# Projection stage: tokens and statistics by pairs of chunks, four banks for the transposes, loops written out

## Chip, cores and metric

One core of a Trainium2 chip. The metric is the device time of the whole kernel in microseconds (us), all stages together. A program for one core is timed several times; the profile shows one execution of it.

## What is computed

Layer norm of the tokens, then attention with relative positions and a mixture of eight experts on the same normalised tokens, and their gated product added to the input.

```python
xn = layernorm(x)                                   # x: (2, 2048, 256) fp32
q, k, v = xn @ Wq.T + bq, xn @ Wk.T + bk, xn @ Wv.T + bv   # 16 heads of 16
scores = (q @ k.T + q @ rel_k[idx]) / sqrt(16)      # idx: clipped distance, 257 rows
w = softmax(scores)
s = (w @ v + w @ rel_v[idx]) @ Wo.T + bo
e = argmax(xn @ Wg + bg)                            # one of 8 experts for a token
g = silu(gelu(xn @ W1[e]) @ W2[e])
out = x + s * g
```

## The kernel before

The kernel has three stages, each a block of its own with a barrier at its end: `project`, `attend` and `experts`. Only `project` concerns us. The 4096 tokens are 32 tiles of 128; four tiles are a chunk of 512 tokens (`CT`), there are eight chunks and four pairs of them (`PAIRS`).

For each chunk the five engines do the following.

- VectorE: `normalise` subtracts mean and scales, a tile at a time, into `xn` (two halves, alternating by chunk).
- TensorE: `turn` transposes the four tiles into the PSUM banks `tp` (two of them, tile k into bank k % 2); ScalarE's own `turn` copies each bank to `xT`. TensorE then makes queries and keys in four groups of 128 features (`queries_keys`, banks `pq`, two), and values with the router's logits for each tile (`values`, banks `pv`, two).
- ScalarE: `bias` copies each query/key group twice, as fp32 (`qf`) and as its first bf16 term; `second` copies the second term. VectorE makes the rests between them: `first_rests` (qf minus first term), `third_terms` (the rest minus second term). Queries and keys are kept so as three bf16 terms each.
- VectorE: `values` adds the bias to values and logits, which frees `pv`. `products` is `first_rests`, `third_terms` and `values` in this order.
- SyncE stores `xn` (`rows_out`) and the query terms (`stacks_out`), GpSimd the key terms.

The statistics come ahead of that: `variance` reads the tiles (`bn_stats`) and makes mean and variance in a few small steps, ScalarE takes the root (`root`), `inverse` makes and refines the reciprocal. SyncE loads tokens in two pieces, the first eight tiles (`x_first`), and after the weights the other 24 (`x_rest`). VectorE's program begins: statistics of 8 tiles, normalise chunks 0 and 1, statistics of 24 tiles, `products` of chunk 0, inverse of the 24, `relative_keys` (the relative key table split in three terms), and then a loop over pairs 1 to 3 with, for c0 = 2, 4, 6: normalise(c0), products(c0 - 1), normalise(c0 + 1), products(c0). TensorE's loop is queries_keys(c0 - 1), turn(c0), values(c0 - 1), queries_keys(c0), turn(c0 + 1), values(c0). ScalarE's is turn(c0), the last second term of c0 - 1, bias(c0), turn(c0 + 1), the last second term of c0, bias(c0 + 1). These are loops of the machine, with registers for addresses and for the semaphore values that are waited for. Every engine runs its own program in order, and all order between them is by semaphores written out by hand.

When all values are done, the router's counts and positions follow (two matmuls into the bank `pr`, some 50 small VectorE steps), and the block ends at the profile's 153.7 us. Attention starts there with loads of what the stage stored.

Of the kernel before, what the change touches and what calls it, by code (L numbers as in the profile page):

```python
# [5 lines left out]
F32 = mybir.dt.float32  # L6
# [6 lines left out]
P = 128  # L13
# [5 lines left out]
DC = D // P  # L19
# [65 lines left out]
def project(nc, io, dram, con, lg_all, pos_i, expert_i):  # L85
# [11 lines left out]
    FIRST, REST = slice(0, QT), slice(QT, TILES)  # L97
    STACK_COUNT = 16 * 2 * TERMS
    with ExitStack() as ctx:
# [26 lines left out]
        tp = [ctx.enter_context(nc.psum_tensor(f"tp{i}", [P, 512], F32)) for i in range(2)]  # L126
# [25 lines left out]
        pr = ctx.enter_context(nc.psum_tensor("pr", [P, 2, TILES * NE], F32))  # L152
# [8 lines left out]
        x_first = sem("x_first")  # L161
        x_rest = sem("x_rest")
# [37 lines left out]
        with nc.Block() as block:  # L200

            @block.sync
            def _(sp):
                sp.dma_start(x_all[:, 0:QT, :], x_v[:, 0:QT, :]).then_inc(x_first, 16)
# [8 lines left out]
                sp.dma_start(x_all[:, QT:TILES, :], x_v[:, QT:TILES, :]).then_inc(x_rest, 16)  # L213
# [9 lines left out]

                sp.wait_ge(rk_split, 3)
                for slot in range(len(KTERM)):
                    sp.dma_start(con["rel_k"][slot * HD:(slot + 1) * HD, :], rk_terms[:, KTERM[slot], :]).then_inc(rk_out, 16)
                with sp.Fori(1, PAIRS) as pair_i:
                    c0 = pair_i * 2
                    stacks_out(sp, 0, c0 - 1, 1)
                    rows_out(c0, 0)  # L230
                    rows_out(c0 + 1, 1)
                    stacks_out(sp, 0, c0, 0)
                stacks_out(sp, 0, CHUNKS - 1, 1)
# [8 lines left out]
            def _(pool):  # L242
# [16 lines left out]
                for b in range(B):  # L259
                    with pool.Fori(b * (PAIRS // B), (b + 1) * (PAIRS // B)) as pair_i:  # L260
# [8 lines left out]
            def _(dve):  # L269
# [15 lines left out]
                def variance(tiles):  # L285

                    for t in range(tiles.start, tiles.stop):
# [12 lines left out]
                def inverse(part, tiles):  # L300

                    vr, rs, tm = var[:, tiles], rstd[:, tiles], tmp[:, tiles]
# [42 lines left out]
                dve.wait_ge(x_first, 16)  # L345
                variance(FIRST)
                inverse(0, FIRST)
                normalise(0, 0, 0)
                normalise(1, 1, 0)
                dve.wait_ge(x_rest, 16)  # L350
                variance(REST)
                dve.wait_ge(w_in, 16 * 8)
                products(0, 0)
                inverse(1, REST)
                relative_keys()
                with dve.Fori(1, PAIRS) as pair_i:
# [3 lines left out]
                    normalise(c0 + 1, 1, pair_i * 16)  # L360
                    products(c0, 0)
                products(CHUNKS - 1, 1)
# [62 lines left out]
            def _(act):  # L425
                def root(part, tiles):
# [1092 lines left out]
```

## Time and profile before

| | |
|---|---|
| median of 3 runs (lowest to highest) | 2452.55 us (2450.58 to 2453.51) |
| the profiled execution | 2450.3 us, of which 2448.7 is its span |
| busy over the span: TensorE, VectorE, ScalarE, GpSimd | 95%, 77%, 68%, 54% |
| in the first 154 us, the projection | 66%, 63%, 45%, 21% |

Times of the rows are microseconds from the start of the span. Engines are PE (TensorE matmul), PEld (TensorE weight load, overlaps PE), DVE (VectorE), ACT (ScalarE), POOL (GpSimd) and SP (SyncE). An fp32 matmul leaves two records. In a row of the timeline several like instructions are merged, with their count behind an x; the time in square brackets is how long the engine had been idle, and what ended it. The granted clock is a share of 2.4 GHz.

### The profile page before, as it was taken

To read this page: it belongs to the slowest core of one execution; us is meant where nothing else is said; L and a number is where in the kernel's file an instruction comes from. 1 tells how busy PE (TensorE), PEld (TensorE's weight loads), DVE (VectorE), ACT (ScalarE), POOL (GpSimd) and SP (SyncE) were. 2 spreads that over 40 slices of the span, in tenths; PEclk is the share of its full clock that TensorE was granted. 3 is DMA by queue.
4 is the path that set the end of the run, shared out by engine and by line. 5 is a ranking of instruction groups with operands and counts; after the bars stand their busy time and mean duration, and the time that the engine had idled before them with its cause. 6 is when DMAs were issued, how large, how long until landed. Compare 5 with 4: busy or idle time off the path is not lost. (4 is left out here: it accounts for less than half of the span.)

```text
span 2448.7 us, 47775 instructions
## 1 busy us (share of the span) xinstructions
PE 2317.8 (95%) x14320; PEld 1162.7 (47%) x14320; DVE 1878.5 (77%) x5150; ACT 1655.4 (68%) x3866; POOL 1319.1 (54%) x3155
## 2 busy tenths in 40 slices
PE   6848999999999999999999999999999998899998
PEld 3412444444444444444444444444444444576675
DVE  6668888888888888888888888888888882333333
ACT  3623888888888888877888888888888876212111
POOL 1235665566656655665566656665665556433332
PEclk8965999999999999999999999999999999999999
DMA  5658899788878888888878877887888752922221
GB/s 158 185 180 269 265 288 288 240 254 256 257 241 256 256 259 251 258 254 261 252 249 255 258 247 250 255 258 245 252 254 261 241 166 75 328 70 64 66 70 48
DMA packets 349574, 541.04 MB, mean 221 GB/s; under 512 B 29056, under 2 KB 257776, under 8 KB 349328
## 3 DMA queue, kind: packets, MB, share of 16 engines
q1 hardware_dynamic: 331872, 502.72, 65.4%
q0 software_dynamic: 17456, 35.33, 4.9%
q8 instruction: 119, 1.95, 0.3%
q14 instruction: 127, 1.04, 0.1%
HBM read 272.60 MB, written 269.43 MB: 221 GB/s over the span
## 5 line engine op out<-in xcount | busy, mean ns | idle before, releaser
L1121 DVE TENSOR_REDUCE part<-ps 128x1 f32<-128x512 f32 (+3 forms) x2048 | 1193.3, 588 | 222.6 <-PE ps L997 206.5
L1162 ACT ACTIVATE probs_T<-pst 128x512 f32<-128x512 f32 (+3 forms) x2048 | 1017.1, 524 | 300.8 <-PE pst L1006 300.7
L997 PE MATMUL ps<-k_front,q_front 96*128 96x512 bf16 x2048 | 804.5, 393 | 15.8 <-DVE part L1119 9.6
L951 PE MATMUL pout<-probs_T,v_far 128*32 128x512 f32 (+3 forms) x4864 | 546.1, 535 | 12.8 <-issue 11.8
L997 PEld LDWEIGHTS ps<-k_front,q_front 96*128 96x128 bf16 x2048 | 197.5, 96 | 434.6 <-DVE part L1121 217.9
L1006 PE MATMUL pst<-q_back,k_left 102*128 102x512 bf16 (+3 forms) x1024 | 352.4, 344 | 2.8 <-ACT probs_T L1162 2.8
L1006 PE MATMUL pst<-q_back,k_right 102*128 102x512 bf16 (+3 forms) x1024 | 350.6, 342 | 4.2 <-ACT probs_T L1162 3.9
L847 POOL TENSOR_TENSOR left<-left 128x256 f32<-128x256 f32 (+5 forms) x768 | 279.5, 364 | 60.2
L1173 ACT ACTIVATE band<-band,negm 128x384 f32<-128x384 f32 (+1 forms) x512 | 309.6, 605 | 2.1 <-POOL negm L898 2.0
L1119 DVE CUSTOM_DVE_ANT_0 band<-ps,band 128x256 f32<-128x256 f32 (+2 forms) x704 | 299.6, 426 | 0.0
L885 POOL TENSOR_TENSOR sh<-rel_ends,rmax 128x8 f32<-128x8 f32 x128 | 25.5, 200 | 493.8 <-DVE rmax L1067 493.8
L951 PEld LDWEIGHTS pout<-probs_T,v_far 128*32 128x32 f32 x4864 | 164.0, 108 | 250.0 <-issue 209.5
L1146 ACT ACTIVATE probs_T<-pband 128x384 f32<-128x384 f32 (+1 forms) x512 | 242.3, 473 | 45.7 <-PE pband L964 42.1
L1154 ACT ACTIVATE rel<-prel 128x257 f32<-128x257 f32 x512 | 204.3, 399 | 73.8 <-PE prel L1014 66.0
L1101 DVE COPY pwin_T<-psmall 128x256 f32<-128x256 f32 x512 | 212.4, 415 | 46.0 <-PE psmall L1028 46.0
L964 PE MATMUL pband<-ident,band 128*128 128x128 f32 x1472 | 247.2, 274 | 0.0
L908 POOL TENSOR_TENSOR rel<-rel,zero 128x1016 f32<-128x1016 f32 x128 | 240.6, 1880 | 0.0
L964 PEld LDWEIGHTS pband<-ident,band 128*128 128x128 f32 x1472 | 185.1, 142 | 100.0 <-issue 21.8
L1028 PE MATMUL psmall<-ident,pwin 128*128 128x128 f32 x1024 | 198.4, 275 | 0.0
L1028 PEld LDWEIGHTS psmall<-ident,pwin 128*128 128x128 f32 x1024 | 135.9, 142 | 107.8 <-issue 26.5
L1014 PE MATMUL prel<-rel_k,q_front 96*128 96x257 bf16 x512 | 144.7, 283 | 31.1 <-DMA q_front<-q_terms 18.1
L873 POOL COPY q_back<-shT 6x128 bf16<-6x128 bf16 x512 | 146.1, 285 | 47.1 <-PE pst L1006 6.3
(164 smaller groups left out, 2414.7 us busy)
## 6 DMA issues: line engine op xcount, KB each, us to landing
rel_scores<-rel SPq DMA_DIRECT2D x128, 1024.0 KB, 8.4
band_probs<-band SPq DMA_DIRECT2D x128, 768.0 KB, 4.0
pwin<-band_probs SPq DMA_DIRECT2D x128, 512.0 KB, 6.1
band<-rel_scores SPq DMA_DIRECT2D x64, 768.0 KB, 6.6
band<-rel_scores SPq DMA_DIRECT2D x64, 576.0 KB, 5.4
w<-in_w_dram SPq DMA_DIRECT2D x16, 1024.0 KB, 16.0
band<-rel_scores SPq DMA_DIRECT2D x64, 128.0 KB, 5.7
q_terms<-terms SPq DMA_DIRECT2D x48, 128.0 KB
```

The source lines that it names most:

```text
L847: nc.gpsimd.tensor_tensor(left[:, :, 0:n], left[:, :, 0:n], left[:, :, n:2 * n], ALU.add).then_inc(left_link, 1)
L908: nc.gpsimd.tensor_tensor(sides, ends.unsqueeze(3).to_broadcast([P, CH, 2, M - 1]), zero_sides, ALU.add).then_inc(sides_done, 1)
L951: return nc.tensor.matmul(pout[32 * g:32 * g + 32, c0:c1], values, probs, start=first, stop=False, skip_group_check=True)
L964: mm = nc.tensor.transpose(pband[:, (i - t.s + 1) * P:(i - t.s + 2) * P], band[t.par][:, i, b * P:(b + 1) * P], con["ident"][:, :])
L997: nc.tensor.matmul(ps1[u % 2][:, :], q_front[a.par][:, a.s * P:(a.s + 1) * P], k_front[a.par][:, u * CW:(u + 1) * CW], start=True, stop=Tr ...
L1006: mm = nc.tensor.matmul(pst[u % 2][:, c0:c1], k[:, t.s * P:(t.s + 1) * P], q_back[t.par][:, u * CW + c0:u * CW + c1], start=True, stop=True)
L1028: mm = nc.tensor.transpose(pnear[:, b * P:(b + 1) * P], pwin[t.r % 2][:, t.g, b * P:(b + 1) * P], con["ident"][:, :])
L1119: ins = nc.vector.tensor_tensor_reduce(dst, src, dst, 1.0, LOWEST, ALU.add, ALU.max, peak)
L1121: ins = nc.vector.tensor_reduce(peak, src, AX_X, ALU.max)
L1146: nc.scalar.activation(probs_T[t.s % 2][:, c0:c1], pband[:, c0 - b0:c1 - b0], ACT.Copy).then_inc(bandT_evac, 1)
L1162: ins = nc.scalar.activation(probs_T[t.s % 2][:, u * CW + c0:u * CW + c1], pst[u % 2][:, c0:c1], ACT.Exp, scale=SCALE)
L1173: nc.scalar.activation(band[y.par][:, y.s, c0:c1], band[y.par][:, y.s, c0:c1], ACT.Exp, bias=negm[y.par][:, y.s:y.s + 1], scale=SCALE).the ...
```

## The change

- The tokens are loaded in four pieces of eight tiles, a pair of chunks each: the first ahead of the weights, the other three behind them, with a semaphore each (`x_in`).
- Statistics are made by pair: `variance(1)` ahead of chunk 0's products, `variance(2)` and `variance(3)` inside pairs 1 and 2, between normalise(c0 + 1) and products(c0), and the `inverse` of the same pair behind products(c0). `root` goes with them on ScalarE: root(1) stands ahead of chunk 0's `bias`, the others between second(c0) and bias(c0 + 1). Chunk 0's second terms are interleaved with its copies as in the other chunks.
- `relative_keys`, and SyncE's stores of its result, move from ahead of the loop into pair 1, behind chunk 2.
- The transposes get four banks instead of two, tile k into bank k; the router's counts use the first of them.
- The loops over pairs are written out on all five engines, so that addresses and waits are constants.

```diff
@@ -123,7 +122,7 @@
         rkT = sb("rkT", [HD, RELS], F32)
         rk_terms = sb("rk_terms", [HD, 3, RELS], BF16)
 
-        tp = [ctx.enter_context(nc.psum_tensor(f"tp{i}", [P, 512], F32)) for i in range(2)]
+        tp = [ctx.enter_context(nc.psum_tensor(f"tp{i}", [P, 512], F32)) for i in range(CT)]
         pq = [ctx.enter_context(nc.psum_tensor(f"pq{i}", [P, 512], F32)) for i in range(2)]
         pv = [ctx.enter_context(nc.psum_tensor(f"pv{i}", [P, 512], F32)) for i in range(2)]
 
@@ -158,8 +157,7 @@
         counts_mm = sem("counts_mm")
         pos_ready = sem("pos_ready")
 
-        x_first = sem("x_first")
-        x_rest = sem("x_rest")
+        x_in = [sem(f"x_in{i}") for i in range(PAIRS)]
         w_in = sem("w_in")
         rk_in = sem("rk_in")
         rk_link = sem("rk_link")
@@ -201,7 +199,11 @@
 
             @block.sync
             def _(sp):
-                sp.dma_start(x_all[:, 0:QT, :], x_v[:, 0:QT, :]).then_inc(x_first, 16)
+                def x_pair(part):
+                    tiles = slice(part * QT, (part + 1) * QT)
+                    sp.dma_start(x_all[:, tiles, :], x_v[:, tiles, :]).then_inc(x_in[part], 16)
+
+                x_pair(0)
                 for t, name in ((wq, "wqT"), (wk, "wkT")):
                     sp.dma_start(t[:, :, :], io[name].rearrange("(c p) n -> p c n", p=P)).then_inc(w_in, 16)
                 sp.dma_start(wvg[:, :, 0:D], io["wvT"].rearrange("(c p) n -> p c n", p=P)).then_inc(w_in, 16)
@@ -210,7 +212,8 @@
                     sp.dma_start(bqk[:, k, :], io[name]).then_inc(w_in, 16)
                 sp.dma_start(bvg[:, 0:D], io["bv"].partition_broadcast(P)).then_inc(w_in, 16)
                 sp.dma_start(bvg[:, D:D + NE], io["bg"].partition_broadcast(P)).then_inc(w_in, 16)
-                sp.dma_start(x_all[:, QT:TILES, :], x_v[:, QT:TILES, :]).then_inc(x_rest, 16)
+                for part in range(1, PAIRS):
+                    x_pair(part)
                 sp.dma_start(rkT[:, :], io["rel_kT"]).then_inc(rk_in, 16)
 
                 def rows_out(c, half):
@@ -220,16 +223,16 @@
                 rows_out(0, 0)
                 rows_out(1, 1)
                 stacks_out(sp, 0, 0, 0)
-
-                sp.wait_ge(rk_split, 3)
-                for slot in range(len(KTERM)):
-                    sp.dma_start(con["rel_k"][slot * HD:(slot + 1) * HD, :], rk_terms[:, KTERM[slot], :]).then_inc(rk_out, 16)
-                with sp.Fori(1, PAIRS) as pair_i:
+                for pair_i in range(1, PAIRS):
                     c0 = pair_i * 2
                     stacks_out(sp, 0, c0 - 1, 1)
                     rows_out(c0, 0)
                     rows_out(c0 + 1, 1)
                     stacks_out(sp, 0, c0, 0)
+                    if pair_i == 1:
+                        sp.wait_ge(rk_split, 3)
+                        for slot in range(len(KTERM)):
+                            sp.dma_start(con["rel_k"][slot * HD:(slot + 1) * HD, :], rk_terms[:, KTERM[slot], :]).then_inc(rk_out, 16)
                 stacks_out(sp, 0, CHUNKS - 1, 1)
                 for of in range(2):
                     for h in range(2):
@@ -257,7 +260,7 @@
 
                 v_pairs = dram["v"].rearrange("(h b) p i d -> b p h (i d)", b=B)
                 for b in range(B):
-                    with pool.Fori(b * (PAIRS // B), (b + 1) * (PAIRS // B)) as pair_i:
+                    for pair_i in range(b * (PAIRS // B), (b + 1) * (PAIRS // B)):
                         c0 = pair_i * 2
                         stacks_out(pool, 1, c0, 0)
                         stacks_out(pool, 1, c0 + 1, 1)
@@ -282,8 +285,10 @@
 
                 link = chain(dve, norm_link)
 
-                def variance(tiles):
-
+                def variance(part):
+
+                    tiles = slice(part * QT, (part + 1) * QT)
+                    dve.wait_ge(x_in[part], 16)
                     for t in range(tiles.start, tiles.stop):
                         v.bn_stats(stats[:, t, :], x_all[:, t, :]).then_inc(stats_done, 1)
                     mn, vr, tm = mean[:, tiles], var[:, tiles], tmp[:, tiles]
@@ -297,8 +302,9 @@
                     link(v.tensor_tensor(tm, tm, tm, ALU.mult))
                     v.tensor_tensor(vr, vr, tm, ALU.add).then_inc(var_ready, 1)
 
-                def inverse(part, tiles):
-
+                def inverse(part):
+
+                    tiles = slice(part * QT, (part + 1) * QT)
                     vr, rs, tm = var[:, tiles], rstd[:, tiles], tmp[:, tiles]
                     dve.wait_ge(std_ready, part + 1)
                     link(v.reciprocal(rs, std[:, tiles]))
@@ -342,23 +348,26 @@
                     third_terms(c, half)
                     values(c)
 
-                dve.wait_ge(x_first, 16)
-                variance(FIRST)
-                inverse(0, FIRST)
+                variance(0)
+                inverse(0)
                 normalise(0, 0, 0)
                 normalise(1, 1, 0)
-                dve.wait_ge(x_rest, 16)
-                variance(REST)
+                variance(1)
                 dve.wait_ge(w_in, 16 * 8)
                 products(0, 0)
-                inverse(1, REST)
-                relative_keys()
-                with dve.Fori(1, PAIRS) as pair_i:
+                inverse(1)
+                for pair_i in range(1, PAIRS):
                     c0 = pair_i * 2
                     normalise(c0, 0, pair_i * 16)
                     products(c0 - 1, 1)
                     normalise(c0 + 1, 1, pair_i * 16)
+                    if pair_i + 1 < PAIRS:
+                        variance(pair_i + 1)
                     products(c0, 0)
+                    if pair_i + 1 < PAIRS:
+                        inverse(pair_i + 1)
+                    if pair_i == 1:
+                        relative_keys()
                 products(CHUNKS - 1, 1)
 
 
@@ -431,10 +441,10 @@
                     wait(act, vg_mm, c * CT - CT)
                     for k in range(CT):
                         act.wait_ge(tr_mm, c * CT + k + 1)
-                        nc.scalar.activation(xT[half][:, :, k * P:(k + 1) * P], tp[k % 2][:, 0:D].rearrange("p (c m) -> p c m", c=DC),
+                        nc.scalar.activation(xT[half][:, :, k * P:(k + 1) * P], tp[k][:, 0:D].rearrange("p (c m) -> p c m", c=DC),
                                              ACT.Copy).then_inc(xT_evac, 1)
 
-                def bias(c, half, stack_count, follow=True):
+                def bias(c, half, stack_count):
 
                     for of in range(2):
                         wait(act, stacked[of][half], stack_count)
@@ -443,29 +453,30 @@
                         b = bqk[:, u // 2, u % 2:u % 2 + 1]
                         nc.scalar.activation(qf[half][u][:, :], pq[u % 2][:, :], ACT.Identity, bias=b)
                         nc.scalar.activation(terms[half][u][:, 0, :], pq[u % 2][:, :], ACT.Identity, bias=b).then_inc(qk_evac, 1)
-                        if u > 0 and follow:
+                        if u > 0:
                             second(c, half, u - 1)
 
                 def second(c, half, u):
                     act.wait_ge(rest_ready, c * 4 + u + 1)
                     nc.scalar.activation(terms[half][u][:, 1, :], qf[half][u][:, :], ACT.Copy).then_inc(second_ready, 1)
 
-                root(0, FIRST)
+                root(0)
                 act.wait_ge(w_in, 16 * 8)
                 turn(0, 0)
                 turn(1, 1)
-                bias(0, 0, 0, follow=False)
-                root(1, REST)
-                for u in range(4):
-                    second(0, 0, u)
+                root(1)
+                bias(0, 0, 0)
+                second(0, 0, 3)
                 bias(1, 1, 0)
-                with act.Fori(1, PAIRS) as pair_i:
+                for pair_i in range(1, PAIRS):
                     c0 = pair_i * 2
                     turn(c0, 0)
                     second(c0 - 1, 1, 3)
                     bias(c0, 0, pair_i * STACK_COUNT)
                     turn(c0 + 1, 1)
                     second(c0, 0, 3)
+                    if pair_i + 1 < PAIRS:
+                        root(pair_i + 1)
                     bias(c0 + 1, 1, pair_i * STACK_COUNT)
                 second(CHUNKS - 1, 1, 3)
 
@@ -474,9 +485,9 @@
                 def turn(c, half):
                     for k in range(CT):
                         pe.wait_ge(xn_ready, c * CT + k + 1)
-                        wait(pe, xT_evac, c * CT + k - 1)
+                        wait(pe, xT_evac, c * CT + k + 1 - CT)
                         for d in range(DC):
-                            mm = nc.tensor.transpose(tp[k % 2][:, d * P:(d + 1) * P], xn[half][:, k, d * P:(d + 1) * P], con["ident"][:, :])
+                            mm = nc.tensor.transpose(tp[k][:, d * P:(d + 1) * P], xn[half][:, k, d * P:(d + 1) * P], con["ident"][:, :])
                         mm.then_inc(tr_mm, 1)
 
                 def queries_keys(c, half):
@@ -515,6 +526,7 @@
                 values(CHUNKS - 1, 1)
 
                 pe.wait_ge(tri_set, 3)
+                pe.wait_ge(xT_evac, TILES)
                 pe.wait_ge(oh_ready, 1)
                 ohv = oh[:, :, :].rearrange("p t e -> p (t e)")
                 nc.tensor.matmul(pr[:, 0, :], before[:, :], ohv, start=True, stop=True)
```

The hunks left out remove the unused slices, remove the loop on TensorE (`with pe.Fori` becomes `for`), and rename. 

## Rows read from the trace of the kernel before

**Rows 1.** Busy time by stretch: PE, PEld, DVE, ACT, POOL, clock, DMA, GB/s.

```profile
0.00:154.00 154.00, 101.97 (x322) 58.38 (x322) 96.90 (x268) 68.78 (x131) 33.09 (x63) 0.92 0.59 170
154.00:238.00 84.00, 57.28 (x124) 12.39 (x124) 65.46 (x155) 24.09 (x55) 42.87 (x117) 0.50 0.76 243
```

**Rows 2.** Timeline of TensorE in steady chunks: start, length, instruction, idle before.

```profile
69.49 3.60 PE L488 MATMUL pq<-xT,wq 128*128 128x512 f32 x8
...
76.35 0.60 PE L479 MATMUL tp<-ident,xn 128*128 128x128 f32 x4
...
78.66 0.71 PE L479 MATMUL tp<-ident,xn 128*128 128x128 f32 x4 [1.71 <-ACT xT L434]
...
81.50 2.05 PE L496 MATMUL pv<-wvg,xT 128*128 128x264 f32 x8 [0.34 <-DVE lg_all L337]
...
125.21 3.60 PE L488 MATMUL pq<-xT,wq 128*128 128x512 f32 x8
...
137.13 2.05 PE L496 MATMUL pv<-wvg,xT 128*128 128x264 f32 x8 [3.12 <-DVE lg_all L337]
```

**Rows 3.** Timeline of VectorE and ScalarE in chunk 3.

```profile
70.17 0.15 DVE L337 TENSOR_TENSOR lg_all<-pv,bvg 128x8 f32 x1
...
71.41 0.69 ACT L444 ACTIVATE qf<-pq,bqk 128x512 f32<-128x512 f32 x1 [4.99 <-PE pq L488]
...
74.28 0.63 ACT L451 ACTIVATE terms<-qf 128x512 bf16<-128x512 f32 x1
...
78.46 2.58 DVE L328 TENSOR_TENSOR terms<-qf,terms 128x512 bf16<-128x512 f32 x4
...
80.96 0.42 DVE L334 TENSOR_TENSOR v_all<-pv,bvg 128x256 f32 x1
```

**Rows 4.** Timeline of the start, up to chunk 2's first matmul.

```profile
12.02 2.67 DVE L315 TENSOR_SCALAR xn<-x_all,mean,rstd 128x256 f32<-128x256 f32 x8
...
12.55 0.71 PEld L479 LDWEIGHTS tp<-ident,xn 128*128 128x128 f32 x4 [12.55 <-issue]
...
17.20 4.59 PE L488 MATMUL pq<-xT,wq 128*128 128x512 f32 x8
...
20.11 0.69 ACT L444 ACTIVATE qf<-pq,bqk 128x512 f32<-128x512 f32 x1 [2.28 <-PE pq L488]
...
21.26 7.93 DVE L288 BATCH_NORM_STATS2 stats<-x_all 128x6 f32<-128x256 f32 x24 [6.57 <-DMA x_all<-in_x_dram]
...
35.74 3.88 PE L496 MATMUL pv<-wvg,xT 128*128 128x264 f32 x8 [8.74 <-DVE lg_all L337]
...
39.42 3.73 PE L488 MATMUL pq<-xT,wq 128*128 128x512 f32 x8
...
55.59 3.60 PE L488 MATMUL pq<-xT,wq 128*128 128x512 f32 x8
```

**Rows 5.** Timeline of VectorE: statistics, inverse and relative keys.

```profile
6.87 2.71 DVE L288 BATCH_NORM_STATS2 stats<-x_all 128x6 f32<-128x256 f32 x8 [6.87 <-DMA x_all<-in_x_dram]
...
10.98 0.20 DVE L304 RECIPROCAL rstd<-std 128x8 f32<-128x8 f32 x1 [0.27 <-ACT std L428]
...
41.27 0.29 DVE L276 CAST rk_terms<-rkT 16x257 bf16<-16x257 f32 x1
...
42.36 0.42 DVE L281 TENSOR_TENSOR rk_terms<-rkT,rk_terms 16x257 bf16<-16x257 f32 x1
```

**Rows 6.** TensorE's gap in chunk 1 (timeline), and busy time behind two gaps.

```profile
49.63 0.96 PE L479 MATMUL tp<-ident,xn 128*128 128x128 f32 x4 [2.62 <-ACT xT L434]
...
49.00:54.00 5.00, 4.37 (x14) 3.58 (x15) 3.50 (x7) 2.14 (x6) 1.83 (x4) 0.66 0.22 57
...
134.00:139.00 5.00, 1.88 (x9) 1.44 (x8) 3.98 (x11) 0.69 (x2) 2.09 (x4) 1.00 0.34 89
```

**Rows 7.** The load of 24 tiles (KB, us to landing), and its last stretch.

```profile
x_all<-in_x_dram SPq DMA_DIRECT2D x1, 3072.0 KB, 14.9
...
12.00:21.00 9.00, 7.94 (x23) 4.47 (x24) 2.67 (x8) 3.94 (x10) 0.00 (x0) 1.00 1.08 360
```

## Prediction of the time after

> **What bounds the kernel now.** I read the stage table first [rows 1]: the stretch up to 154 us is the projection, and none of its engines is busy for more than two thirds of it. After it come 84 us at the lower clock level (0.50 of 2.4 GHz), where attention fills up. Everything behind the projection starts from a block's end, so a microsecond saved in the projection is one saved at the end, unless the clock behaves otherwise later. The attention loop, which holds most of the span, is not touched.
>
> Second, the timeline of a steady chunk. Call T the start of its first query/key matmul on TensorE. T is 69.49 for chunk 3 and 125.21 for chunk 7, so four chunks take 55.72 us, 13.9 each [rows 2]. The order inside gives what ends last [rows 2, 3]: ScalarE's first copy at T + 1.9 (71.41); its first second-term at T + 4.8 (74.28), from where it runs without a gap to the last first-term; VectorE's four third terms from T + 9.0 (78.46), behind its last rest; the first values at T + 11.5 (80.96); only then may TensorE begin the third values matmul, T + 12.0 (81.50), after which it goes on to the next T. The chain is TensorE to ScalarE to VectorE to TensorE. VectorE's normalising sits between the values of the chunk before, whose last addition starts at T + 0.7 (70.17), and the first rest, and has slack. The two-bank wait of the transposes (1.71 us of idle TensorE, 78.66) is not on this chain: without it TensorE would wait the longer at 81.50.
>
> Third, the start [rows 4]. VectorE is done normalising at 14.7 (12.02 + 2.67), then waits until 21.26 for three quarters of the tokens, and reads them until 29.2 (7.93 for 24 tiles), with the small steps still to come. The first rest could have started at 21.4, right after the first terms. Chunk 1 therefore starts only at 39.42, where 13.9 after 17.20 would be 31.1. Chunk 2 starts at 55.59, 16.2 later: VectorE's leftover work and the lower clock.
>
> **The change, part by part**, made against the profiled execution: 2450.3 us, which is its span of 2448.7 and 1.6 around it, and 2.25 under the median of the runs shown, 2452.55.
>
> Prices [rows 5]. Statistics of one pair (8 tiles): from 6.87 to 10.7 (10.98 less VectorE's idle 0.27), 3.8 us. One inverse: from 10.98 to the normalising at 12.02, 1.0. Relative keys: 41.27 to 42.8, 1.5. Normalising four tiles, written out: half of 2.67, 1.3.
>
> Chunk 0, tokens. Pair 1 is a third of the load that landed at 21.26, 14.9 after its issue at 6.3 [rows 7]. No row shows when its third is there. The bounds are the landing of the first third at a steady pace (6.3 + 5.0 = 11.3) and 21.26. Its last two thirds, 2.1 MB, take 5.8 us at the 360 GB/s of 12 to 21 us, so it comes to 15.4 if it goes first; I take that. Its statistics then end at 19.2, and the square root (0.2), which now stands ahead of chunk 0's copies on ScalarE, at 19.5. The Trainium skill ("DMA: Bandwidth & Descriptors", Queues, rings and completion order) says that one DMA engine takes a ring's descriptors in ring order, though completion across engines isn't ordered; by it the early value holds and ScalarE does not wait. No row here shows it.
>
> Chunk 0, four banks. Sixteen transposes now take from 12.55 to 17.20, in step with ScalarE. Alone they'd go at the pace of their weight loads (0.71 for four), 2.9 us: TensorE is free 1.7 earlier. Part of that is lost where the array isn't up to speed yet: the first copy comes 2.9 us after 17.20, not 1.9 as in a steady chunk, and an earlier start needn't move the moment from which it is. Bounds 0 and 1.7, taken: 0.7. So the first copy is at 19.4 instead of 20.11, level with the root.
>
> Chunk 0, VectorE. Statistics of 24 tiles leave, those of 8 lie in its idle time. From the first copy to the next T a steady chunk needs 13.9 - 1.9 = 12.0, less 0.1 for a written-out one (its third values matmul comes at T + 11.92, 137.13, and not T + 12.01): 11.9. Chunk 1 starts at 19.4 + 11.9 = 31.3 (before: 39.42, gain 8.1).
>
> Chunk 1. VectorE's leftover is inverse (1.0) and normalising (1.3) behind T + 0.85: until T + 3.2, in time for the rest that ScalarE wants at T + 4.8. The 0.9 that this chunk lost to relative keys and 24-wide inverse goes, and so does its fall of the clock. Chunk 2 starts at 31.3 + 13.8 = 45.1 (before: 55.59, gain 10.5).
>
> Chunks 2 and 4 take in the statistics of pairs 2 and 3, 3.8 us each, between normalising and the first rest. VectorE: T + 0.85 + 1.3 + 3.8 = T + 5.95, first rest done at T + 6.6; ScalarE's second term, wanted at T + 4.8, starts 1.8 late, and from there ScalarE has no gap. What waits behind the statistics on VectorE is the whole of the chunk's rests; who waits for them is ScalarE, and through it the other copies, then TensorE. Cost 1.85 each, 3.7. Bounds: 0.6 (if the queue catches up behind later copies) and 3.8.
>
> Chunk 3 takes the inverse of pair 2 and the relative keys: T + 0.85 + 1.0 + 1.5 + 1.3 = T + 4.7, rest done at T + 5.4, 0.6 late; with the waits between them 0.7. Chunk 5 has only an inverse: covered by the slack. The root of a pair on ScalarE (0.2) lies in its idle time before the copies. SyncE's six stores of the relative keys move behind chunk 2's stack, where the queue next waits for chunk 3's split: nothing. Two more token loads at its head cost SyncE some 0.5 each, before anything it holds is ready: nothing. GpSimd's stacks are the same.
>
> Loops written out. Six chunks lose 0.1 each of waits against a register, included above (13.8); the branches lie on no chain, since VectorE's normalising has slack. Four banks in the steady chunks: nothing; the idle moves together, to 2.0 us in one piece ahead of the third values matmul. The router's matmuls reuse the first bank behind a wait long fulfilled: nothing.
>
> Sum at one clock. Chunk starts: 45.1, then + 13.8 + 1.85 = 60.8, + 13.8 + 0.7 = 75.3, + 15.65 = 90.9, 104.7, 118.5 for chunk 7 against 125.21: gain 6.7. Of the 10.5 won by chunk 2, 4.4 is given back inside the loop; 0.6 comes from the loops.
>
> **The clock.** It was at the lower level when TensorE came out of its gap at 35.74 (eight values instructions took 3.88 us there and 2.05 in a steady chunk), and again right behind the gap of 2.62 before 49.63 (mean 0.66 over the next 5 us); behind the one of 3.12 before 137.13 it still stood at 2.4 GHz (2.05 again) [rows 2, 4, 6]. A fall costs: the two values matmuls at 35.74 took 3.68 us until 39.42 where steady ones take 1.9, so 1.8; in chunk 1, 16.2 - 13.9 = 2.3 less 0.9 of late rests (VectorE is through with the relative keys at T + 3.4, then come 1.6 of normalising and 0.7 of a rest before the second term wanted at T + 4.8) is 1.4. I take 1.5. After the change, TensorE's gap ahead of the third values matmul (2.0 in a steady chunk, 3.1 in chunk 0) grows to 3.9 in chunks 2 and 4 and 2.7 in chunk 3. Four candidates; by the three rows above about half fall: two, 3.0 us. Net gain 6.7 - 3.0 = 3.7.
>
> **Rivals.**
> (a) The clock holds in all gaps, as it did through 3.12: gain 6.7, so 2452.55 - 6.7 = 2445.9. For: only one of three rows with a gap near 3 us shows a fall in a steady stage. Against: 3.9 us is longer than any gap it was seen to survive.
> (b) The clock falls in all four, gain 0.7: 2451.9. The Trainium skill ("TensorE: Matmul & The Clock Gate", HAM oscillation) tells of kernels in which every wait between short bursts brings the clock down again, which speaks against a change that makes gaps longer; by it I would have this case. The trace agrees only in part: of the rows, 3.12 held.
> (c) Pair 1 of the tokens shares the queue with pairs 2 and 3 and lands with them at 21.26. Then the change doesn't deliver its early tokens: statistics end at 25.1, the root holds ScalarE until 25.3, 5.9 later than 19.4. Net 3.7 - 5.9: 2.2 slower, 2454.8. Against it: the tokens of pair 0 landed by themselves at 6.87 with five loads issued behind them.
> (d) Slower: attention's start. It spends 84 us at the lower level [rows 1], with TensorE 57 us busy, so mostly not bound by it, until it fills up at 238. If the clock comes back later than now, the dense stretch behind 238 runs at half speed and each microsecond of it costs half. From about 18 us of delay (9 us lost, less 3.7) it decides: 20 us give 2452.55 - 3.7 + 10 = 2458.9. Nothing in the profile ties that return to the projection, beyond the moment at which it is reached.
>
> **How the numbers follow.** About 0.2% (4.9 us) is what a measurement of this kernel can tell from no change. Forecast: two falls, 2452.55 - 3.7 = 2448.9 (with one or three falls 2447.4 to 2450.4), chance 0.45. (a) 0.27; (b) 0.14; (c) 0.08; (d) 0.06. Faster by over 0.2%: (a) and the better end of the forecast, 0.27 + 0.10 = 0.37. Slower by over 0.2%: (d), 0.06. The same: the rest, 0.57. The range reaches to (a) with its best start (1.0 more from the banks) and past (b) to the near side of (c): 2444.9 to 2453.9; what it leaves out is most of (c) and (d), and little below.
>
> **What would show it.** Right: chunk 1's first query/key matmul near 31.3 and chunk 2's near 45 to 47; VectorE's first rest at about 20.5; the last projection work some 4 to 7 us before 154; chunks 2 and 4 longer than 13.9 by about 2 each with ScalarE waiting for the rest's line; TensorE's one gap of about 2 us per steady chunk and no wait for the transposes' evacuation. Wrong: statistics of pair 1 starting well behind 15 (then (c)); statistics that cost their full 3.8 in chunks 2 and 4, or nothing; a stage at the lower level that ends far from 84 us after the projection; a steady chunk other than 13.8, which would mean that the banks or the loops were on the chain after all.

## The result, and the profile after

| | before | after |
|---|---|---|
| median (lowest to highest), 20 runs each | 2451.18 us (2448.51 to 2453.51) | 2446.98 us (2442.68 to 2455.86) |
| ratio after / before | | 0.9984, 95% interval [0.9977, 0.9991] |
| profiled execution, its span | 2450.3, 2448.7 | 2442.68, 2440.8 |
| VectorE through with the projection | 153.67 | 147.43 |
| from there to the end of the span | 2295.0 | 2293.4 |

About 3.9 us faster, where 3.7 were forecast. Of the 7.9 us between the two spans 6.2 are the projection's; the profiled execution after is the fastest of its twenty, and the one before lies near the middle of its own.

The timeline of TensorE after; the second column is the length, the bracket the idle time before.

```profile
12.22 3.65 PE L490 MATMUL tp<-ident,xn 128*128 128x128 f32 x16 [12.22 <-DVE xn L321]
15.66 3.95 PE L499 MATMUL pq<-xT,wq 128*128 128x512 f32 x8
...
28.13 2.05 PE L507 MATMUL pv<-wvg,xT 128*128 128x264 f32 x8 [3.12 <-DVE lg_all L343]
30.01 3.60 PE L499 MATMUL pq<-xT,wq 128*128 128x512 f32 x8
...
43.82 3.60 PE L499 MATMUL pq<-xT,wq 128*128 128x512 f32 x8
...
57.24 3.73 PE L507 MATMUL pv<-wvg,xT 128*128 128x264 f32 x8 [3.73 <-DVE lg_all L343]
60.81 3.60 PE L499 MATMUL pq<-xT,wq 128*128 128x512 f32 x8
...
73.02 2.58 PE L507 MATMUL pv<-wvg,xT 128*128 128x264 f32 x8 [2.24 <-DVE lg_all L343]
75.40 4.80 PE L499 MATMUL pq<-xT,wq 128*128 128x512 f32 x8
...
89.47 2.05 PE L507 MATMUL pv<-wvg,xT 128*128 128x264 f32 x8 [3.19 <-DVE lg_all L343]
91.36 3.60 PE L499 MATMUL pq<-xT,wq 128*128 128x512 f32 x8
...
118.98 3.60 PE L499 MATMUL pq<-xT,wq 128*128 128x512 f32 x8
```

Chunk 1 starts at 30.01 where it was 39.42 [rows 4], chunk 7 at 118.98 where it was 125.21 [rows 2]. In between lie 13.81 us for a plain chunk (30.01 to 43.82), 16.99 and 15.96 for chunks 2 and 4, which hold statistics, and 14.59 for chunk 3. The third values matmuls show the clock: eight records take 2.05 us at 2.4 GHz, 3.73 and 2.58 where it had fallen in the gap ahead of them. Such a drop from 2.4 to 1.2 GHz is called a fall below.

VectorE and ScalarE after: the start, and chunk 2.

```profile
14.25 2.71 DVE L293 BATCH_NORM_STATS2 stats<-x_all 128x6 f32<-128x256 f32 x8
...
18.11 0.21 ACT L438 ACTIVATE std<-var 128x8 f32<-128x8 f32 x1 [1.82 <-DVE var L303]
18.23 0.67 ACT L454 ACTIVATE qf<-pq,bqk 128x512 f32<-128x512 f32 x1
...
49.47 1.28 DVE L328 TENSOR_TENSOR qf<-qf,terms 128x512 f32<-128x512 f32 x2
...
50.19 0.63 ACT L461 ACTIVATE terms<-qf 128x512 bf16<-128x512 f32 x1 [1.47 <-DVE qf L328]
```

Pair 1's statistics start without any wait for tokens (14.25), and the first copy comes at 18.23, right behind the root. In chunk 2, whose first query matmul (T) starts at 43.82, the second term starts at T + 6.37 (50.19 - 43.82) and not T + 4.8: 1.6 late.

### The profile page after: what moved, and what is told of

It reads as the page before. It is cut to its first block and busy times, and to the rows that moved or that the text cites. A ratio compares the mean times of both kernels' runs of the same rounds, so it can differ in the third digit from the quotient of the medians.

```text
span 2440.8 us, 47172 instructions
## 1 busy us (share of the span) xinstructions
PE 2311.1 (95%) x14320; PEld 1159.3 (47%) x14320; DVE 1879.4 (77%) x5176; ACT 1654.2 (68%) x3868; POOL 1318.9 (54%) x3155
## 5 line engine op out<-in xcount | busy, mean ns | idle before, releaser
L1009 PE MATMUL ps<-k_front,q_front 96*128 96x512 bf16 x2048 | 803.5, 393 | 15.9 <-DVE part L1131 9.8
L963 PE MATMUL pout<-probs_T,v_far 128*32 128x512 f32 (+3 forms) x4864 | 546.3, 535 | 12.8 <-issue 11.8
```

What stands on the lines that cost most here:

```text
L963: return nc.tensor.matmul(pout[32 * g:32 * g + 32, c0:c1], values, probs, start=first, stop=False, skip_group_check=True)
L1009: nc.tensor.matmul(ps1[u % 2][:, :], q_front[a.par][:, a.s * P:(a.s + 1) * P], k_front[a.par][:, u * CW:(u + 1) * CW], start=True, stop=Tr ...
```

## The experiments

Ratios are against the kernel before on the same chip, with 95% intervals. "End" is where VectorE is through with the projection in the profiled execution (153.67 before, 147.43 after).

| kernel | ratio | median us | chunk 1, chunk 7 start | end |
|---|---|---|---|---|
| after again | 0.9992 [0.9983, 1.0] | 2448.75 | 30.34, 119.36 | 148.37 |
| loops alone | 0.9996 [0.9988, 1.0005] | 2448.58 | 38.27, 123.50 | 151.96 |
| banks alone | 1.0003 [0.9994, 1.0011] | 2449.8 | 39.18, 126.67 | 155.12 |
| one load | 1.0026 [1.0017, 1.0035] | 2456.84 | 39.90, 129.48 | 160.53 |
| two banks | 0.9995 [0.9986, 1.0004] | 2450.42 | 33.82, 124.75 | 155.05 |
| fill | 0.9983 [0.9974, 0.9992] | 2445.0 | 30.58, 120.35 | 148.81 |
| fill short | 0.9969 [0.9958, 0.9981] | 2442.46 | 29.89, 118.33 | 146.59 |
| fill all | 0.9959 [0.9947, 0.9972] | 2440.62 | 30.38, 117.16 | 145.62 |
| spread | 0.9969 [0.9959, 0.998] | 2442.31 | 32.14, 116.41 | 144.86 |
| spread, two banks | 0.9965 [0.9951, 0.9979] | 2441.32 | 33.49, 117.56 | 147.87 |
| spread, fill | 0.9953 [0.994, 0.9966] | 2438.02 | 30.63, 117.16 | 145.41 |
| spread, fill all | 0.9948 [0.9935, 0.9961] | 2437.85 | 30.13, 120.37 | 148.63 |

**The changed kernel again.** No edit.

> The changed kernel itself, as the mark for the three others of this chip. Theory: the projection is what changed and the rest is drift of the clock, so its median is about 3.9 us under the kernel before (0.9984), its projection ends between 147.4 us (two falls of the clock, as in the profile after) and about 150.5 (four falls), and chunks 2 and 4 take 15.7 us or more between first query matmuls. Rival: the first profile's 7.6 us were real for the projection and the timing mean is low for another reason; then the profiled stages behind the projection differ from those of before by the same amount in each profile.

Medians of 2446.98 and 2448.75 in the two sets, against 2451.18 and 2449.83 before: by the ratios 3.9 and 2.0 us gained. The projection ended at 148.37, with falls in chunks 2 and 3 again, and one more in chunk 7's gap, which had held in the first profile (130.91, 2.05 us):

```profile
131.29 2.58 PE L507 MATMUL pv<-wvg,xT 128*128 128x264 f32 x8 [3.12 <-DVE lg_all L343]
```

From chunk 7's start to the end it took 29.01 us, and 28.45 in the first profile. The rest of its span was 2296.7 against 2293.4, with the same code: 3.3 us. Part of that is seen where the experts start. Busy time and clock of 2110 to 2130 us, first after, then after again:

```profile
2110.00:2130.00 20.00, 16.24 (x68) 10.23 (x67) 5.62 (x14) 5.21 (x9) 8.22 (x12) 1.00 0.99 323
```

```profile
2110.00:2130.00 20.00, 15.49 (x53) 9.16 (x54) 4.60 (x13) 4.45 (x9) 7.53 (x11) 0.83 0.99 327
```

Over all fourteen profiles shown here this rest lies between 2292.5 and 2296.7, in no order with the projection's length. So a single profile of this kernel says nothing of 3 us outside the stage that one looks at.

**Tokens in one load.**

```diff
-                for part in range(1, PAIRS):
-                    x_pair(part)
+                sp.dma_start(x_all[:, QT:TILES, :], x_v[:, QT:TILES, :]).then_inc(x_in[1], 16)
...
-                    dve.wait_ge(x_in[part], 16)
+                    dve.wait_ge(x_in[min(part, 1)], 16)
```

> The changed kernel with the tokens of pairs 1 to 3 loaded in one piece again, so that pair 1's statistics start when all has landed. Theory: statistics begin at 21.2 instead of 14.3, end at 25.0, the root holds ScalarE's first copies until 25.2 instead of 18.2, and all behind is 7.0 later; the total is 3 us above the kernel before. Chunks 2 to 4 as in the changed kernel. Rival (the early tokens are not what won the start; leaving out the 24-tile statistics did): chunk 1 starts within 4 us of 30.0.

```profile
21.03 2.71 DVE L292 BATCH_NORM_STATS2 stats<-x_all 128x6 f32<-128x256 f32 x8 [6.50 <-DMA x_all<-in_x_dram]
...
25.02 0.67 ACT L453 ACTIVATE qf<-pq,bqk 128x512 f32<-128x512 f32 x1
```

The first copy moves from 18.23 to 25.02, 6.8 us; the third values matmul from 28.13 to 36.44. The total is 0.26% above before and 3 to 4 in a thousand above after. Besides the late start five gaps fell (chunks 0, 2, 3, 6 and 7), where two and three had fallen in the profiles of the changed kernel; chunks 1, 2 and 4 are as long as there. The early tokens carry the gain: with rival (c) come true, the change would have been slower.

**Loops alone, banks alone**, each in the kernel before: every engine's loop over the pairs, or the transposes' banks and their wait.

```diff
-                with dve.Fori(1, PAIRS) as pair_i:
+                for pair_i in range(1, PAIRS):
```

```diff
-        tp = [ctx.enter_context(nc.psum_tensor(f"tp{i}", [P, 512], F32)) for i in range(2)]
+        tp = [ctx.enter_context(nc.psum_tensor(f"tp{i}", [P, 512], F32)) for i in range(CT)]
...
-                        wait(pe, xT_evac, c * CT + k - 1)
+                        wait(pe, xT_evac, c * CT + k + 1 - CT)
```

> The kernel before with nothing but the loops written out. Theory: register waits cost VectorE's third terms 0.1 us in each of six chunks, so a chunk is 13.8 instead of 13.9 and the projection ends 0.5 to 0.8 us earlier; the total is within noise of before. Rival (the loops were on the chain): chunks of 13.4 or less, and 3 us or more in the projection. Rival (the long straight code has to be fetched): gaps without a releaser on some engine, and a projection that ends later.

> The kernel before with nothing but four banks for the transposes. Theory as predicted (the two-bank wait isn't on the steady chain, the 0.1 per chunk came from the register waits): steady chunks of 13.9, transposes in one piece, chunk 1's start unmoved near 39 since chunk 0's rests wait for the statistics anyway; total as before within 1 us. Rival, for which the run with the loops alone speaks (13.96 a chunk): the banks give the 0.1, steady chunks are 13.8, and both are needed or the banks alone do it.

The loops' run refutes my attribution: its chunks take 13.96 (81.61 to 95.58), not 13.8; the banks' take 13.81 (54.04 to 67.85). VectorE's third terms and ScalarE's last second term, with the loops written out and two banks, then with the machine's loops and four banks:

```profile
90.58 2.65 DVE L328 TENSOR_TENSOR terms<-qf,terms 128x512 bf16<-128x512 f32 x4
...
91.88 0.63 ACT L451 ACTIVATE terms<-qf 128x512 bf16<-128x512 f32 x1
```

```profile
106.32 2.49 DVE L328 TENSOR_TENSOR terms<-qf,terms 128x512 bf16<-128x512 f32 x4
...
107.13 0.68 ACT L451 ACTIVATE terms<-qf 128x512 bf16<-128x512 f32 x1
```

With two banks ScalarE copies two tiles, waits for the transposes of the other two (0.32 us here, 0.25 in the kernel before), and only then makes the last second term, 1.30 us behind the first third term's start (1.23 before); the fourth third term waits for it. With four it comes 0.81 behind it. The four third terms take 2.65 us, 2.58 before and 2.49 with four banks, and the chunks 13.96, 13.90 and 13.81: the same differences. The run with the loops reached chunk 7 1.7 us earlier all the same. Chunk 1 was 0.8 shorter (15.41 instead of 16.17), where VectorE in the kernel before idles 0.66 us at a loop's head with nothing to wait for; but the 1.1 of the start (38.27 instead of 39.42) is no work of the loops, since the 24 tiles' statistics, ahead of any loop, began at 20.17 instead of 21.26, when the tokens were there. The banks' run lost 3.5 in chunk 5, where VectorE waited 3.67 us for a store of normalised tokens (1.64 before) and the clock fell behind it; neither total differs from before.

**Two banks in the changed kernel.**

```diff
-        tp = [ctx.enter_context(nc.psum_tensor(f"tp{i}", [P, 512], F32)) for i in range(CT)]
+        tp = [ctx.enter_context(nc.psum_tensor(f"tp{i}", [P, 512], F32)) for i in range(2)]
...
-                        wait(pe, xT_evac, c * CT + k + 1 - CT)
+                        wait(pe, xT_evac, c * CT + k - 1)
```

> The changed kernel with the transposes back in two banks. Theory now (two banks part TensorE's gap in two, of 1.7 and 0.3 us; four join it to 2.24, and the clock has been seen to fall in that gap in chunks 1, 3, 5 or 6 of three kernels with four banks, in none with two): steady chunks take 13.96 as in the kernel with the loops alone and never a fall; chunk 1 starts 1.5 to 2 us later than 30.0; chunks 2 and 4 still have a gap near 3 us and fall at times. End of the projection at 149 to 150, total 0.5 to 1.5 us above the changed kernel. Rival (four banks do nothing): end and total as the changed kernel.

```profile
14.47 2.71 DVE L293 BATCH_NORM_STATS2 stats<-x_all 128x6 f32<-128x256 f32 x8 [0.20 <-DMA x_all<-in_x_dram]
...
16.78 5.19 PE L499 MATMUL pq<-xT,wq 128*128 128x512 f32 x8
...
30.31 3.67 PE L507 MATMUL pv<-wvg,xT 128*128 128x264 f32 x8 [3.12 <-DVE lg_all L343]
...
45.90 2.05 PE L507 MATMUL pv<-wvg,xT 128*128 128x264 f32 x8 [0.34 <-DVE lg_all L343]
```

The third values matmul of chunk 0 is due at 30.31, 2.2 later than in the profile after. TensorE begins its queries 1.1 later (16.78 for 15.66), and its first eight records take 5.19 us for 3.95. How long these take differs by execution. Over the eight profiles with four banks and early tokens the third values matmul is due between 28.01 and 28.74, and at 30.13 in the other one with two banks and early tokens, so two banks cost 1.4 to 2.3 here. Steady chunks take 13.96 and none fell, but the gaps of chunks 0, 2, 4 and 7 all did. The end, 155.05, lies 6.7 to 7.6 above the changed kernel's; the total only 1 to 3, with intervals that meet.

**Filled gaps.** Matmuls that nobody reads, of 0.9 us each (four take 3.70 below), stand ahead of the third values matmul; `FILL` says how many in which chunk. The first version waited for the transposed copies:

```diff
+    FILL = {0: 3, 2: 4, 3: 2, 4: 4}
...
                     for k in range(CT):
+                        if k == 2 and c in FILL:
+                            pe.wait_ge(xT_evac, (c + 2) * CT)
+                            for _ in range(FILL[c]):
+                                nc.tensor.matmul(tp[0][:, :], wq[:, 0, 0:P], xT[half][:, 0, :], start=True, stop=True)
                         wait(pe, vg_evac, c * CT + k - 1)
```

> The changed kernel with TensorE's gaps of chunks 0, 2, 3 and 4 ahead of the third values matmul filled by three, four, two and four matmuls of 128 x 512 whose result nobody reads. Theory (each fall of the clock costs about 1.5 us, and it falls because of these gaps): no stretch at the lower level between 20 us and the router, chunk 7 starts near 116 against 118.98 with two falls in the profile after, and the total is about 3 us under the changed kernel. Chunks 2 and 4 still take 15.7, since the late second term stays. Rival (falls are not caused by these gaps): lower-level stretches as before in chunks 2 to 4, and the same total. Rival (the fillers themselves run late): third values matmul delayed, chunks longer than 15.7.

```profile
87.41 3.70 PE L509 MATMUL tp<-xT,wq 128*128 128x512 f32 x8 [2.42 <-ACT xT L445]
90.95 1.94 PE L512 MATMUL pv<-wvg,xT 128*128 128x264 f32 x8
```

The clock held, and the fillers were 1.5 us late in chunks 2 and 4, as the last rival said (16.81 and 17.43 us, where 15.3 and 15.9 are seen below). The next two start with the query/key copies instead, first in chunks 0, 2, 3, 4 and 7, then in all eight, as here:

```diff
-    FILL = {0: 3, 2: 4, 3: 2, 4: 4}
+    FILL = {0: 3, 1: 2, 2: 4, 3: 2, 4: 4, 5: 2, 6: 2, 7: 3}
...
-                            pe.wait_ge(xT_evac, (c + 2) * CT)
+                            pe.wait_ge(qk_evac, c * 4 + 3)
...
-                                nc.tensor.matmul(tp[0][:, :], wq[:, 0, 0:P], xT[half][:, 0, :], start=True, stop=True)
+                                nc.tensor.matmul(pq[0][:, :], wq[:, 0, 0:P], xT[half][:, 0, :], start=True, stop=True)
```

> The first filler waited for ScalarE's transposed copies and so began late in chunks 2 and 4 and overran. Here the unread matmuls go to the query bank whose copies are made by then, three, four, two, four and three of them in chunks 0, 2, 3, 4 and 7, so they start right behind the first two values matmuls. Theory: they end before the third values matmul is due, the clock stays at 2.4 GHz from 19 us to the router, chunks take 13.8 but for 15.3 (chunk 2), 14.1 (chunk 3) and 16.0 (chunk 4), chunk 7 starts at 30.0 + 13.8 + 15.3 + 14.1 + 16.0 + 2 x 13.8 = 116.8 and its projection ends near 145.3; total 2 to 3 us under the changed kernel and about level with the one with spread statistics plus 2.5. Rival (falls come anyway, for the array's mean load): a lower-level stretch in chunks 2 to 4.

> The changed kernel with TensorE's gap filled by unread matmuls in every chunk (3, 2, 4, 2, 4, 2, 2, 3 in chunks 0 to 7). Theory: no stretch at the lower level from 19 us to the router, chunk 7 starts at 29.9 + 13.8 + 15.3 + 14.1 + 15.9 + 2 x 13.8 = 116.7, the projection ends at 145.1; median 1 to 2 us under the kernel that fills only chunks 0, 2, 3, 4 and 7. Rival (falls come from elsewhere): a lower-level stretch in spite of it.

Busy time and clock from 20 to 130 us, after and with all gaps filled:

```profile
20.00:130.00 110.00, 88.77 (x288) 51.11 (x286) 72.14 (x195) 61.56 (x120) 26.21 (x43) 0.97 0.53 151
```

```profile
20.00:130.00 110.00, 105.56 (x337) 58.50 (x336) 73.70 (x199) 61.90 (x120) 27.99 (x46) 1.00 0.53 155
```

With all gaps filled no chunk is at the lower level; chunks 1 to 6 take 13.82, 15.31, 14.10, 15.92, 13.82 and 13.81, and the end is 145.62: this is the change at one clock. The kernel with short fills fell once, in chunk 5's gap of 2.24, which it left open (14.86, and 14.46 for chunk 6). The timed runs tell more than one profile: with all gaps filled they lie between 2440.09 and 2441.02, the twelve of the changed kernel's second set, on another chip, between 2442.65 and 2450.86. The clock's mean over the whole kernel, which is on record for each timed run, was 0.977 to 0.978 with the fillers and 0.973 to 0.976 in the twelve. That falls in the projection make this width is likely, but no profile was taken of those executions, and the profiles account for less than the medians: the projection ends 1.8 and 2.8 us earlier with the fillers, while the ratios speak for 6 to 8.

**Spread statistics.** A pair's eight reads move one chunk ahead: two behind the normalising, two behind each of three first rests, in the time in which VectorE waits for ScalarE there. The small steps stay where they were, and the relative keys go from chunk 3 to chunk 7.

```diff
                    normalise(c0, 0, pair_i * 16)
-                    products(c0 - 1, 1)
+                    ahead = []
+                    if pair_i + 1 < PAIRS:
+                        t0 = (pair_i + 1) * QT
+                        read(t0)
+                        read(t0 + 1)
+                        ahead = list(range(t0 + 2, t0 + QT))
+                    products(c0 - 1, 1, ahead)
                    normalise(c0 + 1, 1, pair_i * 16)
                    if pair_i + 1 < PAIRS:
-                        variance(pair_i + 1)
+                        variance(pair_i + 1, 0)
...
-                    if pair_i == 1:
+                    if pair_i == 3:
                        relative_keys()
```

> The changed kernel with the statistics of pairs 2 and 3 moved a chunk earlier into VectorE's gaps: two reads ahead of the first rest, two behind each of the first three rests, the small steps ahead of the next chunk's first rest; the relative keys move from chunk 3 to chunk 7. Theory (the statistics in one block cost 1.85 us in chunks 2 and 4, the keys 0.7 in chunk 3, and the longer gaps bring the clock down): all chunks behind the first take 13.8, chunk 7 starts at about 30.0 + 6 x 13.8 = 112.8 against 118.98, the clock does not fall between chunks, and the total is 6 to 7 us under the changed kernel. Rival (VectorE's work delays the end wherever it stands): chunk 7 at 117 or later, total within 2 us of the changed kernel. Rival (the steady gap of 2.2 us is enough to bring the clock down at times): single chunks of 15 or more.

> Spread statistics with two banks and no filler. Theory: no gap over 1.8 us but those of chunks 0 and 7 (3.1), so no fall between; chunks of 13.96, chunk 1 at 31.5 to 32 (or 33.5 if the clock falls in chunk 0's gap), chunk 7 at 115.3 to 118, projection ends at 143.8 to 146.5. Total within 1 us of the spread kernel with four banks: what the banks give per chunk and at the start they lose in falls. Rival (falls have nothing to do with how the gap is parted): a stretch at the lower level in a steady chunk here too.

> Spread statistics, and the filler in the gaps of chunks 0 and 7 alone. Theory: the fall in chunk 0's gap of 3.1 us, which cost the spread kernel 2.1 us there and 1.1 in chunk 1, is gone, and no other gap is longer than 2.3; chunk 7 starts at 30.0 + 6 x 13.8 = 113.0 and the projection ends near 141.5, 12 us before that of the kernel before; total near 2440 at a median of 2449.8 before. Rival: the steady gaps of 2.24 bring the clock down in some chunk, and the end is 142.5 or later.

> Spread statistics and every gap filled (3, 2, 2, 2, 2, 2, 2, 3). Against the changed kernel with every gap filled it differs only in where VectorE makes the statistics and the relative keys, so it gives their cost with the clock held: theory 1.5 (chunk 2) + 2.1 (chunk 4) + 0.3 (chunk 3) = 3.9 us; chunk 7 starts at 29.9 + 6 x 13.8 = 112.8 and the projection ends at 141.2. Total near 2437 at 2449.7 before. Rival: the gain per chunk is smaller since other waits come up (chunk 3 or 4 of 14.1 or more).

With four banks chunks 2 to 6 take 13.81, 14.10, 13.80, 13.81 and 13.82: the cost of the statistics is gone. In chunk 3 0.3 stays wherever the keys stand: ScalarE's first copy, which waits for TensorE alone, comes at T + 2.3 there and at T + 2.0 elsewhere, and no run shows why. But chunk 0's gap, which held in the profile after, fell:

```profile
28.46 3.88 PE L519 MATMUL pv<-wvg,xT 128*128 128x264 f32 x8 [3.12 <-DVE lg_all L349]
```

That cost 1.8 us there and 1.1 in chunk 1 (14.93). With two banks and no filler chunks 1, 2, 4, 5 and 6 take 13.96 or 13.97 and chunk 3 14.25, none at the lower level, as forecast; the gaps of chunks 0 and 7 both fell, and the ratios with two and four banks, 0.9965 and 0.9969, are level. With four banks and fillers in chunks 0 and 7 alone, the clock fell in the plain gaps of chunks 1 and 3:

```profile
42.55 3.63 PE L524 MATMUL pv<-wvg,xT 128*128 128x264 f32 x8 [2.24 <-DVE lg_all L350]
...
72.14 2.53 PE L524 MATMUL pv<-wvg,xT 128*128 128x264 f32 x8 [2.24 <-DVE lg_all L350]
```

With all gaps filled, six chunks run as expected to 99.48; then chunk 6 lost 7 us to something else:

```profile
106.13 0.69 ACT L467 ACTIVATE qf<-pq,bqk 128x512 f32<-128x512 f32 x1 [10.00 <-DMA q_terms<-terms]
```

ScalarE waited for the store of chunk 4's query terms. That wait is in the profile before too, 5.21 us, nearly all of it covered. So this profiled execution (2443.45) is the slowest of its five, the others being 2437.15 to 2438.45. The timed ratio, 0.9948 against 0.9959 for all gaps filled without spreading (there with four unread matmuls and not two in chunks 2 and 4, whose gaps are longer), speaks for about 3 us with intervals that overlap; up to chunk 6 the profiles give 103.35 - 99.48 = 3.9, of which 0.25 is chunk 1's earlier start (30.13 for 30.38) and 3.6 the statistics. By its timed ratio this kernel beats both the kernel before and the changed one.

## Why the prediction was right, and where not

- **The number**: 3.7 us forecast and 3.9 measured (2.0 in the second set), and this nearness is partly luck. In the two profiles the projection ended 6.2 and 5.3 us earlier, not 3.7: the start gave more than I thought, and the falls took less.
- **What bounds a chunk**: right for the chain through ScalarE, VectorE and the third values matmul, which set each start. Wrong for the two-bank wait, which I had put off this chain.
- **Tokens by pairs**: right in the mechanism. They landed at 14.5 (the run with two banks) and not at 15.4, the statistics waited for nothing and ended at 18.1, not 19.2; one load costs 6.8 us at the first copy.
- **Four banks at the start**: mis-sized. I took 0.7 between bounds of 0 and 1.7; the runs give 1.4 to 2.3. The sixteen transposes took 3.4 us instead of 4.6 (I had 2.9), and the slow first matmuls, which I expected to eat up part of this, did not: their eight records took 3.6 to 4.5 us with four banks and 4.1 to 5.2 with two. Chunk 1 started at 30.0 instead of 31.3.
- **Four banks in steady chunks, "nothing", and loops, 0.1 a chunk**: both wrong, and the sum right by luck. The written-out chunk I read the 0.1 from was chunk 7, which has no transposes for ScalarE to copy; it was that, and not its constants, which made it shorter. The banks give 0.1 to 0.15 a chunk; the loops alone make a steady chunk 0.06 longer.
- **Statistics in chunks 2 and 4, 1.85 each**: measured at one clock 1.5 (15.31) and 2.1 (15.92), 3.6 in sum against 3.7. The 0.6 between the two stands ahead of the statistics: normalising takes 1.98 us in chunk 4 and 1.37 in chunk 2, one of its four instructions 1.03 instead of 0.41. Chunk 3: 0.3 instead of 0.7, and none of it the keys'. Longer than plain inside the loop: 3.9, where I had 4.4.
- **Sum at one clock**: 6.7 predicted, 8.1 with all gaps filled (153.67 less 145.62).
- **The clock**: the number of falls was right for the first profile, their price not: they cost 1.7 and 0.5 and not 1.5 each. They came in two of my four candidates, chunks 2 and 3, but the sizes of the gaps were off: 3.73 and 3.19 in chunks 2 and 4, where I had 3.9, and a plain 2.24 in chunk 3, where I had 2.7. The second profile had a third fall, in chunk 7 (0.55), which was none of the four. I had counted steady gaps as safe. Over all these profiles 7 of 35 open gaps of 2.24 fell, and none of 20 that two banks part in 1.7 or 1.8 and 0.3; if both sorts fell alike, all seven would come in the joined ones in 3 cases of 100. So the banks' gain, some 2 at the start and 0.1 a chunk, is probably in part given back in falls. This is the side of rival (b): of the Trainium skill's account ("TensorE: Matmul & The Clock Gate", HAM oscillation), the runs bear out that plain waits between bursts bring the clock down, though not each time.
- **Rivals**: (c) did not come true; its delay at the first copy, 5.9, measured 6.8, and its price, 2.2 slower, was too low: the run with one load is 0.26% or 6.4 us slower than before, with the further falls. (d) neither: the clock came back 83.9 us behind the projection's end in the profile before (237.6), and 84.0 and 83.3 in the two of the changed kernel. (a), no fall at all, was seen only with fillers.

What stays open is how the 2 to 4 us in the medians come out of a projection that is some 6 us shorter in the profiles: by more falls in the other executions, by the rest of the kernel, or both.

## What to carry to other kernels

Read what work moves off an idle start as carefully as what it runs into: here chunk 2 began 11.8 us earlier and some 4 of them were given back at one clock, because a block of 3.8 us was put ahead of the one operation that the next engine waits for, while the same work in pieces between the waits cost nothing that could be seen. When two versions differ in a step, compare chunks that do the same work. Joining an engine's small gaps into one can give back part of what it saves, where the clock falls in gaps; a few unread matmuls in every gap held the clock in the profile, and by the timed ratios were worth 6 to 8 us.

## What the runs showed of the hardware

The same gap falls in one execution and holds in the next: chunk 7's, 3.11 and 3.12 us long, held in one profile of the changed kernel and fell in the other; chunk 0's, 3.12 us and behind the same instructions, held in both and fell in the one with spread statistics. Falls were seen in gaps as short as 2.24 us, and gaps of up to 3.36 (chunk 4 with one load) survived. One fall costs from 0.5 to 2.9 us (the most in chunk 0 with spread statistics, 1.8 there and 1.1 in the next chunk), by how much of the matmuls behind it comes before the clock is back.
